# Expert tile 0 taken from the rows of two blocks and turned in the last attention block

**Profile.** How to read it: one execution, slowest core, us unless ns; L and a number is a source line. 1 busy time by engine, 2 the same in 40 slices (tenths; PEclk the granted TensorE clock), 3 DMA queues, 4 the chain that set the end, 5 groups by cost and what they waited for, 6 DMA issues and landing times.

```text
span 447.1 us, 9510 instructions
## 1 busy us (share of the span) xinstructions
PE 382.8 (86%) x3086; PEld 267.5 (60%) x3087; DVE 262.3 (59%) x733; ACT 188.5 (42%) x316; POOL 187.5 (42%) x186
## 2 busy tenths in 40 slices
PE   2968899978998868447998999999999999999970
PEld 2623235323433412135896898989898989998860
DVE  5363768876675474876598555555555555565530
ACT  2526996995599528504521222222222222221210
POOL 7203865557665865760057322222222222222221
PEclk9988999996999967876998999999999999999996
DMA  7223464544364354223159523232323333323221
GB/s 222 89 79 97 137 206 150 165 143 152 107 213 136 125 167 142 85 84 90 25 127 213 89 42 53 42 51 44 50 44 48 44 51 52 54 37 50 25 25 12
DMA packets 37694, 42.09 MB, mean 94 GB/s; under 512 B 4276, under 2 KB 32540, under 8 KB 37660
## 3 DMA queue, kind: packets, MB, share of 16 engines
q1 hardware_dynamic: 30508, 32.30, 24.6%
q0 software_dynamic: 7152, 9.34, 13.5%
HBM read 27.55 MB, written 14.08 MB: 93 GB/s over the span
## 4 chain that ended last, share of the span: by engine, by line
PE 67%; DVE 12%; POOL 6%; ACT 5%; issue 4%; DMA 3%; SPq 1%; DVEq 0%; POOLq 0%; ACTq 0%
PE ps L833 22%; PE ps L846 16%; PE ps L689 5%; PE ps L670 4%; PE ps L652 3%; PE ps L859 3%; POOL lists L514 3%; PE ps L636 3%; PE ps L607 2%; PE ps L699 2%; DVE ps L1125 1%; PE ps L810 1%; DMA arena<-in_L_xcond_Wo 1%; ACT arena L973 1%; DVE arena L1386 1%
## 5 line engine op out<-in xcount | busy, mean ns | idle before, releaser
L833 PE MATMUL ps<-arena,fcw 128*128 128x256 f16 (+1 forms) x1104 | 121.2, 261 | 4.1 <-DVE arena L1431 2.5
L1042 ACT ACTIVATE arena<-ps 128x512 f32<-128x512 f32 x78 | 46.6, 597 | 162.0 <-PE ps L833 157.8
L833 PEld LDWEIGHTS ps<-arena,fcw 128*128 x1104 | 97.6, 99 | 17.9 <-issue 6.0
L846 PE MATMUL ps<-prw,arena 128*128 x768 | 95.2, 274 | 2.2 <-DVE arena L1386 2.2
L1384 DVE CAST arena<-arena 128x512 f16<-128x512 f32 x78 | 33.8, 433 | 93.7 <-ACT arena L1042 93.4
L846 PEld LDWEIGHTS ps<-prw,arena 128*128 128x128 f16 x768 | 75.2, 98 | 11.7 <-issue 2.9
L571 POOL DMA_INDIRECT out<-x_in,y_row x20 | 31.6, 1579 | 86.8 <-DVE x_in L1391 76.6
L571 POOL DMA_INDIRECT out<-attnT,y_row x19 | 29.6, 1556 | 73.2 <-DVE attnT L1391 67.8
L1386 DVE TENSOR_TENSOR arena<-arena 128x512 f16<-128x512 f32 x78 | 54.1, 693 | 2.7
L500 POOL TENSOR_TENSOR fcw<-w_stage,fcw 128x512 f16<-128x512 f32 x32 | 36.6, 1157 | 35.8 <-ACT w_stage L981 35.5
L973 ACT ACTIVATE arena<-ps,d_col 77x1024 f32<-77x1024 f32 x32 | 35.4, 1108 | 33.2 <-PE ps L674 32.9
(11 more groups left out here) (196 smaller groups left out, 436.8 us busy)
## 6 DMA issues: line engine op xcount, KB each, us to landing
w_stage<-in_L_ffn_fc_w SPq DMA_DIRECT2D x32, 256.0 KB, 3.1
w_stage<-in_L_ffn_proj_w SPq DMA_DIRECT2D x32, 256.0 KB, 3.0
lists<-x SPq DMA_DIRECT2D x9, 258.0 KB, 5.4
qT<-lists SPq DMA_DIRECT2D x8, 258.0 KB, 2.7
xnT<-lists SPq DMA_DIRECT2D x8, 258.0 KB, 2.7
x_in<-in_x SPq DMA_DIRECT2D x4, 512.0 KB, 3.6
x<-in_x SPq DMA_DIRECT2D x4, 512.0 KB, 4.7
out<-x SPq DMA_DIRECT2D x4, 512.0 KB, 4.2
```

The lines of the kernel that those rows point to most:

```text
L833: last = pe.matmul(o, fcw[:, bass.ds(w + ((2 * k + wp) * F + f * P), P)], xT16[:, s, xp, k * rows:(k + 1) * rows], start=(n == 0), stop=(n ...
L846: last = pe.matmul(ps[:, YB[s], h * D:(h + 1) * D], h16[:, step, hp, f2 * LIST_TILE + h * P:f2 * LIST_TILE + (h + 1) * P], prw[:, bass.ds( ...
L1042: act.activation(h32[:, step % 2, :], ps[:, HID[step % 2], :], ACT.Gelu, scale=1.0 / W_SCALE).then_inc(gelu_ready, 1)
```

**Timings so far.**

| | before |
|---|---|
| time, median of 3 runs (lowest to highest) | 447.44 us (446.83 to 448.37) |
| the profiled execution: its own time, its span | 448.83 us, 447.1 us |
| TensorE matmul busy | 382.8 us, 86% |
| VectorE, ScalarE, GpSimd busy | 262.3, 188.5, 187.5 us |
| TensorE busy in 150 to 175 us, granted clock | 18.48 us, 0.73 |
| in 175 to 192 us | 7.64 us, 0.83 |
| in 192 to 206 us | 7.48 us, 0.74 |
| in 300 to 350 us | 48.96 us, 1.00 |
| one piece of weights on ScalarE (L981 alone), on GpSimd (L500) | 620 ns, 1157 ns |
| one scatter on GpSimd (L514) | 976 ns |
| the last wait on an addition to `out`, from 432.43 us | 3.72 us |

**Reference program.**

```python
x = x + xcond(layernorm(x), ctx, ctx, tau, delta, Wq, bq, Wk, bk, Wv, bv, Wo, bo)
# xcond: scores*tau + delta, / sqrt(16), softmax over 77 keys, @ v, @ Wo.T + bo
x = x + ffn(layernorm(x), gate_w, fc_w, proj_w)
# ffn:
gates = softmax(xt @ gate_w)                   # 2048 rows, 8 experts
top_v, top_i = top_k(gates, 2); top_v /= sum(top_v)
h  = gelu(einsum('nd,edf->enf', xt, fc_w))     # 256 -> 1024
eo = einsum('enf,efd->end', h, proj_w)         # 1024 -> 256
out = sum of the two chosen experts' eo, weighted by top_v
```

**Change tried.** Tile 0 is now made of rows of blocks 0 and 1: `first_table` (unit 2 of the last block) finds the first expert with a full tile there, the load stands behind weight piece 6 of the last block, and unit 12 turns and splits the tile, in a bank and a buffer of its own. `early_tables` counts that tile off and fills tiles 1 to 3. The weight pieces are ordered by layer and then by row (all `fc_w` in the first two blocks, then `proj_w` for all experts, a pair of row groups at a time), and tile 0's outputs wait for their pieces step by step. Of the last block's 16 pieces nine stay in its units and seven go into the steps of tile 0. What stood between the last block and tile 0 (the early tables, the division, the projection, the residual, the second layernorm) is now put by `last_steps` into tile 0's steps. The scatters of older blocks are put in two groups behind weight pieces 2 and 4; in the last block the bias addition stands at piece 7 and the scatters of block 2 at piece 9. The plans of all blocks are new. The last half tile runs both output steps of the one before it in its first step.

```diff
+PE_LAST = dict(first_rows=(5, 2), values=((7, 8), (8, 9), (14, 15), (1, 1)), outputs=(2, 2, 3, 3), second_rows=9, logits=11, turn=11, ranks=14)
+ACT_LAST = dict(first_rows=(8, 1), second_rows=9, logits=10, both_rows=15, gap=12)
+DVE_LAST = dict(next=2, ahead=(7, 14, 15), divide=((10, 10), (0, 1)), residual=(3, 7), rstd2=7, scale2=7, choose=11, notes=13, places=14)
...
-    "last": (1, 1, 0, 2, 0, 0, 1, 1, 2, 1, 2, 0, 1, 1, 2, 1),
+    "last": (3, 0, 0, 1, 1, 0, 0, 0, 1, 0, 0, 1, 1, 0, 1, 0),
...
-LAST_PLAN = dict(second_rows=(0, 1), logits=(0, 2), turn=(0, 3), ranks=(1, 0), counts=(1, 2), full=(1, 3), half=(2, 0))
-AHEAD = 1
+LAST_PLAN = dict(divide=((-1, 0), (-1, 0)), outputs=((0, 1), (0, 1), (0, 1), (0, 2)), residual=((0, 1), (0, 1)), early=(0, 1),
+                 rstd2=(0, 3), scale2=(0, 3), second_rows=(1, 0), logits=(1, 1), turn=(1, 1), ranks=(1, 3), counts=(2, 0), full=(2, 1), half=(3, 0))
+LATE = {(0, 0): 3, (0, 1): 0, (0, 2): 0, (0, 3): 4}
+SCATTERS = dict(rows=((2, 4), (2, 4)), last=9, bias=7)
+FIRST_TILE = dict(table=2, load=6, rows=12, store=6, residual=8)
+AHEAD = 0
...
+        def piece(k, c):
+
+            n = U * k + c
+            if n < E * T:
+                return True, n // T, n % T
+            return False, (n - E * T) % E, (n - E * T) // E
...
             def outputs(t, s, step, w):
                 pe.wait_ge(hid_split, NP * t + step + 1)
+                if isinstance(t, int) and t == 0:
+                    pe.wait_ge(w_high, E * (T + step + 1))
+                    pe.wait_ge(w_rest, E * (T + step + 1))
...
+                    if not pre and c == FIRST_TILE["load"]:
+
+                        sp.wait_ge(tables_ready, 1)
+                        sp.wait_ge(q_made, KD * NBLK)
+                        sp.wait_ge(scattered, 16 * 2 * T * (NBLK - 2))
+                        load_tile(0, 0)
...
-            sp.wait_ge(tables_ready, 1)
+            sp.wait_ge(tables_ready, 2)
             sp.wait_ge(pv_made, NG * NBLK)
             sp.wait_ge(scattered, 16 * 2 * T * (NBLK - 1))
-            for t in range(2):
-                load_tile(t, t)
+            load_tile(1, 1)
+            for c in range(LAST_PIECES, U):
+                load_piece(NBLK - 1, c)
             store_x1(NBLK - 1)
...
-            pe.wait_ge(pos_ready, NBLK - 1)
-            for t in range(T):
-                project_outputs(NBLK - 1, t)
...
-            pe.wait_ge(tables_ready, 1)
-            pe.wait_ge(w_high, NBLK * U)
-            pe.wait_ge(w_rest, NBLK * U)
...
+            pe.wait_ge(w_high, E * T)
+            pe.wait_ge(w_rest, E * T)
...
-                    if c == U - 2 and k == NBLK - 1:
-                        residual_bias(k)
+                    if c == SCATTERS["last"] and k == NBLK - 1:
                         scatter(k - 1)
-                    weight_rest(k, c)
                     if c == POOL_PLAN["residual"] and k >= 1:
                         residual_bias(k - 1)
+                    if c == SCATTERS["bias"] and k == NBLK - 1:
+                        residual_bias(k)
+                    done = 0
+                    for at, count in SCATTERS["rows"]:
+                        if c == at and k >= 2:
+                            scatter(k - 2, done, count)
+                        done += count
+                    weight_rest(k, c)
```

More of the change, by code:

```diff
@@ L115, in build @@
     assert EARLY * LIST_TILE + E * (LIST_TILE - 1) <= 2 * (N - BLK) + LIST_TILE - 1
+    assert LIST_TILE + E * (LIST_TILE - 1) <= 2 * (N - 2 * BLK) + LIST_TILE - 1
+    assert sum(CHUNKS["last"]) + sum(LATE.values()) == U
     NE = NF - EARLY
@@ L229, in build @@
         lgT = xnT[:, 1, 0, 0:P]
-        halves = [qT[:, :, :].rearrange("p k n -> p (k n)"), xnT[:, 0, :, :].rearrange("p k n -> p (k n)")]
+        xT_first = x_in[:, 0:T // 2, :].rearrange("p t d -> p (t d)").bitcast(F16).rearrange("p (c n) -> p c n", c=2)
+        halves = [xnT[:, 0, :, :].rearrange("p k n -> p (k n)"), qT[:, :, :].rearrange("p k n -> p (k n)")]
         x_list = [h[:, 0:SUB * ROW].rearrange("p (h r) -> p h r", h=SUB) for h in halves]
         half_list = [h[:, i * ROW:(i + 1) * ROW] for h in halves for i in range(2)]
-        tab_q, tab_x = (h[0:1, SUB * ROW:] for h in halves)
+        tab_x, tab_q = (h[0:1, SUB * ROW:] for h in halves)
         tab_w = [w.rearrange("p (t e) -> p t e", e=SEG) for w in (tab_q[:, 0:NE * SEG], tab_q[:, NE * SEG:2 * NE * SEG], tab_x[:, 0:NE * SEG])]
-        tab_s = tab_x[:, NE * SEG:NE * SEG + 16 * SEG].rearrange("p (i s e) -> p i s e", i=16, s=2)
+        tab_v = v[0:1, :, :].rearrange("p b d -> p (b d)")
+        tab_s = tab_v[:, 2 * E * MAXT:2 * E * MAXT + 16 * SEG].rearrange("p (i s e) -> p i s e", i=16, s=2)
+        tab_e = tab_v[:, 2 * E * MAXT + 16 * SEG:2 * E * MAXT + 16 * SEG + 3 * EARLY * E].rearrange("p (i t e) -> p i t e", i=3, e=E)
         tab_k = kT[0:1, :, :, :].rearrange("p m b k -> p (m b k)")
@@ L294, in chunks_at, with stage_dram, stage_sb, split_dst @@
             return range(sum(CHUNKS[kind][:u]), sum(CHUNKS[kind][:u + 1]))
[L296 to L310, removed]
+        LAST_PIECES = min(U, SCATTERS["last"] + STAGES)
+        def piece(k, c):
[3 more added lines that the diff above has]
+            return False, (n - E * T) % E, (n - E * T) // E
+        def stage_dram(k, c):
+            is_fc, e, t = piece(k, c)
+            if is_fc:
+                kd, half = divmod(t, 2)
+                return fc_w[e, kd * P:(kd + 1) * P, half * CH:(half + 1) * CH]
+            return proj_w[e, 2 * t * P:(2 * t + 2) * P, :].rearrange("(h p) n -> p h n", p=P)
+        def stage_sb(k, c):
+            s = w_stage[:, c % STAGES, :]
+            return s if piece(k, c)[0] else s.rearrange("p (h n) -> p h n", h=2)
+        def split_dst(k, c, part):
+            is_fc, e, t = piece(k, c)
+            if is_fc:
+                kd, half = divmod(t, 2)
+                at = e * WE + (2 * kd + part) * F + half * CH
+                return fcw[:, at:at + CH]
             w = prw[:, :].rearrange("p (f c n) -> p f c n", c=2, n=D)
-            return w[:, bass.ds(e * (F // P) + 2 * t, 2), part, :]
+            return w[:, e * (F // P) + 2 * t:e * (F // P) + 2 * t + 2, part, :]
         def rows_at(t):
-            return None if t == NT - 1 else NP - 1 if t == EARLY - 1 else 1 if t < NF else 0
+            return None if t == NT - 1 else NP - 1 if t in (0, EARLY - 1) else 1 if t < NF else 0
+        def list_bank(t, s):
+            return MAXB[1] if isinstance(t, int) and t == 0 else XB[s]
+        def list_parts(t, s):
+            return xT_first if isinstance(t, int) and t == 0 else xT16[:, s]
         def steps_of(t):
@@ L363, in store_x1, with load_piece, load_tile, load_next_tile @@
                 sp.dma_start(out[bass.ds(k * BLK, BLK), :].rearrange("(t p) d -> p t d", p=P), x1[:]).then_inc(out_stored, 16)
+            def load_piece(k, c):
+                wait(sp, w_rest, U * k + c + 1 - STAGES)
+                sp.dma_start(stage_sb(k, c), stage_dram(k, c)).then_inc(stage_loaded[c % STAGES], 16)
+            def load_tile(t, slot):
+                at = sp.value_load(tile_row[0:1, bass.ds(t, 1)], min_val=0, max_val=DUMMY)
+                sp.dma_start(x_list[slot], lists[bass.ds(at, LIST_TILE), :].rearrange("(h p) r -> p h r", p=P)).then_inc(list_loaded[slot], 16)
+            def load_next_tile(t, slot):
+                sp.wait_ge(lx_made, t - 1)
+                sp.wait_ge(taken, t - 1)
+                load_tile(t, slot)
             def body(k, post=True, pre=True):
@@ L369, in load_rows @@
                     load_block(x_in, j, x_loaded)
[L371 to L375, removed]
+                for c in range(U if pre else LAST_PIECES):
+                    load_piece(k, c)
                     if not post and c == STAGES - 1:
@@ L505, in residual_bias, with scatter @@
                 pool.tensor_tensor(x1[:], x1[:], bo_sb[:].rearrange("p (o d) -> p o d", o=1).to_broadcast([P, T, D]), ALU.add).then_inc(x_bias_added, 1)
[L507 to L512, removed]
-                    for t in range(T):
-                        pool.indirect_dma_start(lists[:, :], bass.IndirectOffsetOnAxis(ap=pos[:, s, t:t + 1], axis=0),
-                                                rows[:, t, s, :], None).then_inc(scattered, 16)
+            def scatter(k, first=0, count=2 * T):
+                if first == 0:
+                    pool.wait_ge(rows_copied, k + 1)
+                    pool.wait_ge(pos_ready, k + 1)
+                    settle(pool, pool_passed)
+                for i in range(first, first + count):
+                    s, t = divmod(i, T)
+                    pool.indirect_dma_start(lists[:, :], bass.IndirectOffsetOnAxis(ap=pos[:, s, t:t + 1], axis=0),
+                                            rows[:, t, s, :], None).then_inc(scattered, 16)
             def free_rows(k):
@@ L552, in _ @@
                         batch_values(1)
-            free_rows(NBLK - 2)
```

(107 more changed lines are left out.)

74 lines of the change are left out of this document (29 added, 45 removed).

**After the run.** Faster: a run takes 3.8% less time than it did.

The changed kernel took 431.03 us (median of four runs, 430.11 to 431.31) beside 447.13 us (445.04 to 448.37) for the kernel before: ratio 0.9619, 95% interval 0.9578 to 0.9661. The profiled span went from 447.1 to 429.5 us.

The account below looks back on a forecast made before the run. Where the change acts, TensorE was taken as bound by a chain through other engines. Minus 14.5, plus 2, plus 2 to 3, minus 4, zero and minus 1 were summed as minus 15 to 18: 431 us, range 424 to 439.

Parts of the forecast that it names:

- a last block that loses a wait: Last attention block: TensorE's 5.40 us wait at 160.55, whose chain runs through the bias addition, should mostly go: minus 4 us.
- tile 0 filling the time of the scatters: Behind the last block: hidden matmuls start near 184.5 and fill the time; tile 1 starts near 202.5, not 217.3: minus 14.5 us.
- the chain ending in tile 1: Junction to the tiles: the chain of scatters and load does not vanish but now ends in tile 1, starting near 202.5.
- plus 2 to 3 us: Tile 0's last output: four late weight pieces go through ScalarE and GpSimd just as it wants them, costing 2 to 3 us.
- everything given back: Behind tile 1's start: second rows, logits and choice, about 2 us; at tile 0: seven late weight pieces, plus 2 to 3.
- minus 15 to 18: Whole kernel: the prediction's stated sum of its terms in us, giving 431 us.
- the scatters start 2.3 us earlier and land near 196: Behind the last block: block 2's eight scatters start 2.3 us earlier and land near 196 instead of at 198.44 us.
- the 6 us for issue, load, turning and copies: Between the scatters' landing and the tile's hidden matmuls: these steps add about 6 us as before (198.44 to 204.68).
- The first blocks: First attention blocks: they keep their amount of work, so zero change.
- The end: Last two half tiles: reordered, they let one chained addition start earlier, minus 1 us.
- The forecast of the other side: Slower case, 453 us: last block's softmax held up 10 us, tile 1 waiting as long as it gains; chance of slower 0.04.

**Why the prediction came out.**

The forecast was 431 us, and 431.03 us was measured. The path was right (a last block that loses a wait, tile 0 filling the time of the scatters, the chain ending in tile 1), the sizes were not: one gain was sized at less than half of what it was, one nearly half too high, and that the two errors met is luck. The stated sum is loose as well. Its terms add up to minus 14.5 to 15.5 us, or, if "plus 2 to 3 us" covers everything given back, to minus 16.5 to 17.5; the minus 15 to 18 named there matches neither.

**Main cause, first half: the last attention block, 46.30 to 35.92 us.** The prediction gave this 4 us, the wait of 5.40 us on VectorE that hung on a late bias addition. Here the size failed, for two reasons. First, the wait cost about twice its length: TensorE, idle for 5.40 us, then worked 11.95 us without a gap at a granted clock of 0.50, about 6 us more than at 1.00 (an estimate from value matmuls of 1.93 and 1.06 us). The Trainium skill, "TensorE: Matmul & The Clock Gate", section "What's actually happening", tells of two levels, 1.2 and 2.4 GHz, of which activity releases the upper. The traces agree (0.50 through the 11.95 us behind the wait, 1.00 from 155 us to the last value matmuls in the kernel after), but what the clock cost is taken from the rows. Second, the bias addition was only one of the things that waited for GpSimd. Its eight scatters hold it for 10 us, and in that time it also frees no staging buffer, so ScalarE stands at a weight piece that cannot be loaded and the exponentials stand behind it. With the bias addition moved alone, in the kernel before, the block took 41.43 us and TensorE waited 3.71 us on ScalarE instead. With seven of the sixteen pieces taken out as well, but the scatters still ahead of the first piece, it took 43.63. With the scatters moved behind the second piece on top, it took 34.62 us (one execution), all unit plans being those of before. And with all sixteen pieces put back into the block of the changed kernel, at their old places in the units and with the order of bias addition and scatters kept, it took 44.72 us. So the cause is what waits behind the scatters together with the number of pieces that the block must split: neither the order nor the seven pieces gave the whole gain without the other, and the new unit plans were not needed for it.

**Main cause, second half: tile 0 fills the time of the scatters, 34.03 to 24.08 us from the last value matmuls to tile 1.** The prediction said that hidden matmuls would start right behind the last block and that the chain of scatters and load would end in tile 1: it did, as 7.46 us of waiting ahead of tile 1's rows. With tile 0 loaded and turned only behind the block, and the last rows' projection, residual and the early tables ahead of it, this stretch was 32.47 us again, 8.4 more, while the last block kept its length. But the prediction set this gain at 14.5 us, and 9.95 were measured. The step that failed is "the scatters start 2.3 us earlier and land near 196", together with the 6 us for issue, load, turning and copies behind that. Relative to the last value matmuls the scatters started only 0.4 us earlier (3.42 us behind them instead of 3.80), since GpSimd now waited 2.06 us for the rows' places. Before and after:

```profile
187.06 0.98 POOL L514 DMA_INDIRECT lists<-rows,pos  x1 [0.16 <-issue]
```

```profile
176.87 0.98 POOL L550 DMA_INDIRECT lists<-rows,pos  x1 [2.06 <-DVE pos L1249]
```

By the trace the places were late because VectorE's steps to them ran beside GpSimd's bias addition and weight pieces: the first of these steps (L1230) took 2.10 us, and 0.17 us later on, for the last block's rows. The load was issued 17.56 us behind the last value matmuls instead of 16.27: the early tables, which now stand in tile 0's steps, were ready 1.9 us after the scatters had landed, because a cast of three numbers in them took 3.85 us. It ended with three of the late weight pieces on GpSimd (190.14 and 190.11 us); in every other kernel that was run, this cast (of three or four numbers) came while GpSimd split no weights and took 0.16 to 0.22 us. And twelve output matmuls of tile 0, 2.77 us at the low clock, stand between the turned rows and tile 1's first hidden matmul. Their inputs were ready at 182.68 us, and only TensorE's order kept them out of the wait; a kernel with them ahead of the turning was not run.

**What was given back.** Predicted were 2 us for the last rows' steps and 2 to 3 us for four weight pieces that tile 0's last output would wait for. No wait stands ahead of that output; the late pieces cost about 1.9 us elsewhere, through the cast that held up tile 1's load. With all sixteen pieces back in the last block the cast took 0.22 us and the stretch to tile 1 was 1.6 us shorter (22.48). The last rows' steps cost more, and further on: from tile 1 to the half tiles the changed kernel lost 3.8 us (2.63 and 1.14). The last block's rows now get their second layernorm, logits and places inside tile 1, their scatters start 17.9 us behind tile 1's start instead of 14.5, and the last of them takes 6.96 us to land; tile 4, formed from those lists, waits 3.22 us for its rows and begins at the low clock (2.50 us for twelve matmuls instead of 1.47). Before, that chain ended in time. With tile 0 turned only behind the block the wait ahead of tile 4 stayed (3.16 us), so it does not come from tile 0 being early. No run moved these steps, so this cause is read from the traces, not shown by an experiment.

**The small terms.** The first blocks were forecast at zero and took 0.57 us more, which says nothing: the same work took 134.82 and 140.59 us in two other executions. The end was forecast at minus 1: the last half tile and the additions behind it gave 1.95 us back and the half tiles took 0.34 more; no run took this apart.

**The forecast of the other side** (453 us, if scatters and new work held up the last block by 10 us and tile 1 waited for the late pieces) did not come. A kernel of nearly that length was seen, for the second reason only: with bias addition and pieces moved and the scatters left at the head of the block it took 452.71 us, though its last block was shorter than before (43.63 us), because TensorE then waited 13.16 us for the seven pieces ahead of tile 0.

**What to carry to other kernels.**

Of each long run of one engine's work (here 10 us of scatters) list everything that waits behind it, buffers to be freed among it, and move all of it: taking away one wait hands the time to the next. Price a wait of TensorE with the slow clock that follows it, from rows at both levels. And a sum that comes out right says little about its terms: compare stage by stage before believing it.

**What the runs showed of the hardware.**

A cast of three numbers on VectorE (1x3, float to integer) took 3.85 us, from 186.29 to 190.14 us, while a cast of one number in the last block took 0.14. GpSimd ended a scatter at 186.72 and ran three weight pieces from 186.74 to 190.11:

```profile
186.29 3.85 DVE L1383 CAST tile_w<-kT 1x3 int32<-1x3 f32 x1
```

```profile
186.74 3.37 POOL L535 TENSOR_TENSOR prw<-w_stage,prw 128x512 f16<-128x512 f32 x3
```

The Trainium skill, "SBUF — State Buffer", section "Who interferes with whom", says that casts in a two-port mode and GpSimd's instructions take a shared port pair as an exclusive lock, so that the later one blocks until the other is done. The trace agrees in the ending (190.11 and 190.14 us), though the cast stood through three instructions of GpSimd and not one; which of the two held the pair first, and whether this cast ran in such a mode, it doesn't show. Beside scatters the cast was not held up (0.16 us with tile 0 turned behind the block). The same as with the weight pieces is seen with a 128x4 operation that took 2.10 us (0.17 elsewhere) beside GpSimd's bias addition, 170.18 to 172.56 us.

The last of eight scatters took 6.96 us to land with eight stores of 258 KB under way (issued from 216.47 us on); block 2's last scatter, before, took 2.51 us. What made it longer no run took apart.
